# Ten zero products at launch, and another order of TensorE and ScalarE in the last eight slots

## The diff under test

TensorE multiplies the zeroed tile `rows` with itself ten times before it waits for the first loads; the result in `ps_o` is not used. From slot 72 on, ScalarE and TensorE leave their general order for a `last_slot` each. TensorE multiplies the LSTM first, then the plain layer, and where no gate products are left (slots 76 to 79) it takes the plain layer's next input products ahead of turning the LSTM's result. ScalarE takes the LSTM's tanh first; in slots with the second half of a gate pair it seeds the LSTM accumulator from the stored half and directly from `ps_k`, and stores the other half after the hidden state.

```diff
--- before.py
+++ after.py
@@ -32,6 +32,10 @@
 LSTM = 14
 RNN3 = 16
 SLOTS = T + RNN3
+
+LAST = T + 8
+
+WARM = 10
 
 
 
@@ -410,6 +414,21 @@
                 wait(act, gates_done, t)
                 nc.scalar.activation(ps_lstm[:], gate_x[:, t % 3], ACT.Copy).then_inc(gate_seeded, 1)
 
+            def seed_gates_first_half(t):
+                act.wait_ge(gate_x_kept, 2 * (t // 2) + 1)
+                wait(act, gates_done, t)
+                nc.scalar.activation(ps_lstm[0:N], gate_x[0:N, t % 3], ACT.Copy)
+
+            def seed_gates_second_half(t):
+
+                act.wait_ge(gate_x_mm, t + 2)
+                nc.scalar.activation(ps_lstm[N:2 * N], ps_k[0:N], ACT.Copy).then_inc(gate_seeded, 1)
+
+            def keep_second_half(t):
+
+                wait(act, gate_seeded, t)
+                nc.scalar.activation(gate_x[N:2 * N, t % 3], ps_k[N:2 * N], ACT.Copy).then_inc(gate_x_kept, 1)
+
             def split_x2(i):
                 act.wait_ge(x2_done, i // 2 + 1)
                 wait(act, gate_x_mm, 2 * i)
@@ -523,6 +542,34 @@
                     last = nc.scalar.activation(g, g, ACT.Copy, scale=2.0)
                 last.then_inc(wh_doubled, 1)
 
+            def last_slot(slot):
+                v, t, w = step_of(slot, GATE_X), step_of(slot, LSTM), step_of(slot, LSTM - 1)
+                second = v is not None and v % 2 == 1
+                if v is not None and not second:
+                    split_x2(v // 2)
+                if t is not None:
+                    lstm_gates(t)
+                rnn_tanh_step(slot)
+                if slot + 1 < SLOTS:
+                    seed_rnn(slot + 1)
+                keep_hidden(slot)
+                if t is not None:
+                    lstm_tanh_c(t)
+                if second:
+                    seed_gates_first_half(w)
+                    seed_gates_second_half(w)
+                elif w is not None:
+                    seed_gates(w)
+                if t is not None:
+                    keep_h2(t)
+                if second:
+                    keep_second_half(v)
+                elif v is not None:
+                    keep_gate_x(v)
+                v = step_of(slot + 1, GATE_X)
+                if v is not None:
+                    seed_gate_x(v)
+
             def double_gate_bias():
                 act.wait_ge(ld_gate_bias, 16)
                 g = gate_bias[:, :, 2 * P:3 * P]
@@ -530,6 +577,9 @@
 
             seed_rnn(0)
             for slot in range(SLOTS):
+                if slot >= LAST:
+                    last_slot(slot)
+                    continue
                 rnn_tanh_step(slot)
                 if slot + 1 < SLOTS:
                     seed_rnn(slot + 1)
@@ -942,10 +992,31 @@
                                      start=(f == 0 and m == 0), stop=(f == F - 1))
                 last.then_inc(o_mm, 1)
 
+            pe.wait_ge(zeroed, 1)
+            for _ in range(WARM):
+                nc.tensor.matmul(ps_o[:, 0:D], rows[:, 0:P], rows[:], start=True, stop=True, skip_group_check=True)
             pe.wait_ge(ld_first, 64)
             prime(ps_rnn[:, 0:D], identity[:], rnn_w[0][:, 0, 0])
             rnn_inputs(0)
+            def last_slot(slot):
+                v, t = step_of(slot, GATE_X), step_of(slot, LSTM)
+                if t is not None:
+                    lstm_step(t)
+                rnn_step(slot)
+                turn_rnn(slot)
+                if v is not None:
+                    project_gates(v)
+                elif slot + 1 < SLOTS:
+                    rnn_inputs(slot + 1)
+                if t is not None:
+                    turn_lstm(t)
+                if v is not None:
+                    rnn_inputs(slot + 1)
+
             for slot in range(SLOTS):
+                if slot >= LAST:
+                    last_slot(slot)
+                    continue
                 rnn_step(slot)
                 t = step_of(slot, LSTM)
                 if t is not None:
```

## What the kernel has to compute

```python
x = x + _L0_cond_ref(x, cond, ...)   # next_h = tanh(prev_h @ Wh + x_t @ Wx + b), 64 steps
x = x + _L1_cond_ref(x, cond, ...)   # window attention with 16 heads of 64, then @ WO
x = x + _L2_cond_ref(x, cond, ...)   # LSTM:
    a = x_t @ Wx + b + prev_h @ Wh
    i, f, o, g = sigmoid(a0), sigmoid(a1), sigmoid(a2), tanh(a3)
    next_c = f * prev_c + i * g
    next_h = o * tanh(next_c)
x = x + _L3_cond_ref(x, cond, ...)   # like layer 0
```

## The kernel as it stood

| | before |
|---|---|
| time, median of 3 | 744.02 us |
| profiled execution | 744.87 us, span 743.1 us |
| PE busy, whole span | 688.1 us (93%) |
| PE busy, 40 to 640 us | 579.79 of 600.00 us, granted clock 1.00 |
| granted clock, 8 to 20 us, 20 to 40 us | 1.00, 1.00 |
| granted clock, 720 to 730 us, 730 to 744 us | 0.84, 0.62 |
| starts of the LSTM products (L838), slots 72 to 77 | 698.14, 703.93, 710.06, 715.91, 722.04, 728.21 us |
| VectorE's update at the end of slot 77 (L635) | 733.08 us |
| first tanh of the plain layer after it (L385), slot 78 | 735.75 us |
| last addition of slot 79 (L359), then its store | 739.71 us, 740.19 us |

### Profiler output for the unedited kernel

How to read it: one execution, slowest core, us unless ns; L and a number is a source line. 1 busy time by engine, 2 the same in 40 slices (tenths; PEclk the granted TensorE clock), 3 DMA queues, 4 the chain that set the end, 5 groups by cost and what they waited for, 6 DMA issues and landing times.

```text
span 743.1 us, 12936 instructions
## 1 busy us (share of the span) xinstructions
PE 688.1 (93%) x4217; PEld 471.5 (63%) x4217; DVE 587.9 (79%) x966; ACT 446.5 (60%) x1026; POOL 420.1 (57%) x452
## 2 busy tenths in 40 slices
PE   5867989999999999999999999999999999897985
PEld 2555757676666767676766767676766667564543
DVE  2679998988889897988888897988888897886221
ACT  3634365756666675757666665757566665655562
POOL 1138766755666565666566565765566675556001
PEclk9999999999999999999999999999999999999996
DMA  8932111111111121211111120212111111200000
GB/s 289 304 98 68 29 36 23 29 30 40 35 42 44 22 57 22 57 30 50 30 37 44 36 51 16 57 30 57 23 36 44 43 29 22 51 15 2 14 15 15
DMA packets 22114, 36.62 MB, mean 49 GB/s; under 512 B 3616, under 2 KB 11424, under 8 KB 21408
## 3 DMA queue, kind: packets, MB, share of 16 engines
q1 hardware_dynamic: 22048, 35.80, 18.0%
HBM read 13.76 MB, written 4.19 MB: 24 GB/s over the span
## 4 chain that ended last, share of the span: by engine, by line
PE 69%; DVE 11%; ACT 9%; issue 7%; DMA 3%; POOL 1%; SPq 0%; DVEq 0%; ACTq 0%; POOLq 0%
PE ps_lstm L838 14%; PE ps_k L859 7%; PE ps_k L861 6%; PE ps_k L860 6%; PE ps_rnn L809 4%; PE ps_rnn L816 4%; PE ps_o L859 4%; PE ps_o L860 4%; PE ps_o L861 4%; PE ps_att L901 3%; ACT gate_x L434 3%; PE ps_q L860 3%; PE ps_q L859 3%; PE ps_q L861 3%; DVE weighing L696 3%
## 5 line engine op out<-in xcount | busy, mean ns | idle before, releaser
L335 POOL TENSOR_TENSOR att<-relay_weight,relay_d 128x512 f32<-128x512 f32 x64 | 68.2, 1066 | 117.1 <-DVE relay_weight L663 109.9
L838 PE MATMUL ps_lstm<-lstm_wh,h 128*64 128x512 f32 x512 | 123.4, 603 | 10.0 <-ACT h L463 7.9
L696 DVE TENSOR_TENSOR weighing<-ps_q,key 128x1536 f32<-128x1536 f32 (+1 forms) x84 | 113.4, 1370 | 6.6 <-issue 2.8
L340 POOL TENSOR_TENSOR weighing<-weighing 128x512 f32<-128x512 f32 x64 | 86.0, 1343 | 56.2 <-DVE weighing L675 56.1
L675 DVE TENSOR_TENSOR weighing<-ps_w,key 128x1536 f32<-128x1536 f32 (+1 forms) x84 | 113.4, 1369 | 1.1
L703 DVE TENSOR_REDUCE score<-weighing 128x24 f32<-128x1536 f32 x64 | 112.2, 1753 | 2.2
L434 ACT ACTIVATE gate_x<-ps_k 64x512 f32<-64x512 f32 x128 | 75.9, 593 | 53.0 <-PE ps_k L861 52.1
L345 POOL TENSOR_TENSOR att<-weighing 128x512 f32<-128x512 f32 x64 | 82.1, 1282 | 9.5 <-POOL weighing L342 0.4
L342 POOL TENSOR_TENSOR weighing<-weighing,att 128x512 f32<-128x512 f32 x64 | 82.2, 1284 | 0.0
L385 ACT ACTIVATE rows<-ps_rnn 128x256 f32<-128x256 f32 (+1 forms) x80 | 27.2, 340 | 88.8 <-PE ps_rnn L816 88.6
L809 PE MATMUL ps_rnn<-rnn_w,X 128*64 128x256 f32 (+1 forms) x640 | 76.0, 361 | 0.4 <-ACT ps_rnn L397 0.4
(11 more groups left out here) (103 smaller groups left out, 1612.7 us busy)
## 6 DMA issues: line engine op xcount, KB each, us to landing
key<-key SPq DMA_DIRECT2D x128, 128.0 KB, 2.2
out<-X SPq DMA_DIRECT2D x16, 256.0 KB, 2.5
X<-x_in SPq DMA_DIRECT2D x10, 256.0 KB, 3.1
rnn_w<-rnn_in SPq DMA_DIRECT2D x2, 512.0 KB, 4.1
key<-wk_in SPq DMA_DIRECT2D x1, 1024.0 KB, 7.6
weighing<-wq_in SPq DMA_DIRECT2D x1, 1024.0 KB, 10.6
lstm_wh<-wv_in SPq DMA_DIRECT2D x1, 1024.0 KB, 12.2
X<-x_in SPq DMA_DIRECT2D x1, 1024.0 KB, 13.4
```

The costliest lines, as they stand in the source:

```text
L340: nc.gpsimd.tensor_tensor(mix[:, 0], mix[:, 0], mix[:, 1], ALU.add).then_inc(mix_pair, 1)
L696: last = nc.vector.tensor_tensor(prod[:, j:j + n], ps_q[:].unsqueeze(1).broadcast_to([P, n, HALF]), key[:, h, a:a + n], ALU.mult)
L838: last = nc.tensor.matmul(ps_lstm[half * N:(half + 1) * N], h2[:, k], lstm_wh[:, k, half], start=False, stop=(k == KT - 1), skip_group_che ...
```

## Expected

Bounds: at launch TensorE's lower clock, then the output weights' load; TensorE in the middle; the LSTM's own loop in the tail. Launch 0.5, tail 3.6 and clock 0.5 sum to 4.6 us: 739.4 us, range 737.6 to 741.3 us.

## On the chip

Faster: a run takes 1.3% less time than it did.

The changed kernel takes 734.22 us (median of four runs, 734.00 to 735.67) against 744.00 us: ratio 0.987, interval 0.9856 to 0.9885. It is faster by 9.8 us, over twice the forecast of 4.6 us.

What follows compares the result with a forecast made beforehand.

Steps and rivals of the forecast that it cites:

- Launch: Slots 0 to 2 end some 2.5 us sooner by an earlier clock; the output weights' load leaves about 0.5 us.
- Slots 72 to 75: LSTM's loop of 5.8 to 6.1 us shortens by 0.2 to 0.3 us each, plus 0.4 us once: about 1.2 us.
- The order in slots 76 to 79: Plain layer's products leave the loop from slot 76 to 77, 1.4 us; input products precede the turn after 77, 1.0 us.
- The clock in the tail: Denser slot 76 may keep the clock up: slot 77's LSTM products take 1.94 instead of 2.87 us; half counted, 0.5 us.
- The slower side: Ten zero products at the lower level delay the first real product by 5 us, low clock in tail: 746 us; slower 0.02.

## Review

### Why the direction was right and the size wrong

The main cause of the 9.8 us: ScalarE no longer stores the gate products (input products of the LSTM's later steps) ahead of the LSTM's hidden state, on which the next LSTM products wait. With these copies alone behind the hidden state, TensorE's order old and no zero products, the kernel took 738.32 against 743.03 us. Of these 4.7 us, 2.2 us are the shorter slots 72 to 75 in the profile, and 2.5 us lie behind them, where TensorE then stayed longer at its upper level. TensorE's order adds to that only with ScalarE's: both orders without the zero products took 735.25 against 743.68 us, with every product of slots 76 to 79 at the upper level. Below, a slot is one pass of the loop, which takes one time step of each layer, and the tail is the time from the start of slot 72's LSTM products to the end of the span.

- **Launch, forecast 0.5 us: the mechanism was right.** The forecast was that the raised clock helps slots 0 to 2 by some 2.5 us and that the wait for the output weights takes nearly all of it. With the zero products alone the lead was 3.60 us at slot 3, more than forecast, and 0.22 us at slot 4, and ScalarE waited 5.22 us for the weights. The time was 742.46 against 743.68 us, a ratio whose interval (0.9967 to 1.0006) holds 1. What is left depends on when the load lands, which the forecast held fixed: the tanh of slot 4 starts 2.05 us after the landing with zero products and 2.71 us before, which makes 0.66 us at an equal landing. The Trainium skill's page "TensorE: Matmul & The Clock Gate" (What's actually happening) says that the lower level is the default and that activity releases it; the trace agrees, with the eight products of the attention's relay keys at 1.94 instead of 3.68 us behind 6.14 us of zero products.
- **Slots 72 to 75, forecast 1.2 us with the 0.4 us of slot 72: wrong, they gave 3.6.** The step that failed was "the gate products still lie between the two turns on TensorE, so the new order saves only 0.2 to 0.3 us each". A turn puts a layer's result the other way round for its next products. The gate products do lie there, but before the change they cost nothing: TensorE idled 0.69 us ahead of the LSTM's turn, waiting for VectorE. The time was lost behind the turn, where ScalarE spent 1.19 us on storing the gate products and 0.60 us on the seed before it copied the hidden state. Starts of the LSTM products were 5.79 to 6.13 us apart before, 5.42 to 5.43 us with the copies alone moved (2.2 us over the four slots), and 5.02 to 5.33 us with TensorE's order too (1.0 us more). Besides, slot 72's products start 0.44 us sooner, since the plain layer's hidden products no longer stand before them. Only after the change do the gate products hold the loop up: slots 73 and 75, where a seed waits for them, take 5.33 and 5.32 us, slots 72 and 74 5.02 and 5.06 us.
- **The order in slots 76 to 79, forecast 2.4 us: right in place, but priced at the lower level.** The plain layer's input and hidden products left the loop from slot 76 to 77 and the input products left the path behind slot 77. I took their prices, 0.99, 1.12 us and the like, from stretches where the clock was low. In a kernel with the old orders, TensorE's gaps in slots 76 to 79 were filled with ten products of unused results, so that the clock stayed up: slot 76 took 5.47 us and the rest 11.93 us; with both orders 4.93 and 11.46 us. So the order itself gives 1.0 us, or 0.8 us if the 0.2 us that the fill takes in slots 78 and 79 are left out.
- **The clock in the tail, forecast 0.5 us: mis-sized.** I counted half of the LSTM products of slot 77 (1.94 for 2.87 us). But the plain layer's products around them were low as well (0.99 and 1.12 instead of 0.66 us): filling the gaps in the old order, with nothing else changed, took the tail of the profile from 44.96 to 41.30 us and the time from 743.03 to 740.90 us. Executions of the kernel before differ in this: among 14 on one chip, one with a mean granted clock of 0.997 took 740.86 us, and the ten at 0.986 and 0.987 took 743.06 to 744.95 us.
- **The sum.** In the profiles: 2.2 us from the copies and 1.0 us from TensorE's order in slots 72 to 75, 0.44 us at slot 72, 3.66 us from the clock and 1.0 us from the order in slots 76 to 79 make 8.3 us, against 4.1 us forecast for them. By the medians both orders alone gave 8.4 us; the term of the clock is taken from an execution near the slow end of the times before (744.87 us) and is smaller in the median one. In the profile of the changed kernel 2.5 us of lead come on top, 1.26 of them because the weights landed earlier in that execution; its median is 1.0 us below that of both orders alone, which is not clear of the noise.
- **The slower side, 746 us from zero products that hold up the first real one: did not come.** The first real product starts at 7.60 us against 7.67 us. There was a slower side elsewhere: TensorE's order with ScalarE's old one took 749.62 us, because the LSTM's tanh then queues behind that of the plain layer, which TensorE now finishes last (2.95 us from the start of the LSTM products to their tanh, against 1.99 us); in one slot the LSTM products fell to the lower level besides (3.27 us).

What stays open: in slot 76 with the copies alone moved, TensorE idled 2.09 us before the turn as it did before the change, and the products behind that gap still ran at the upper level there (0.66 us) but not before (0.99 us). Which activity keeps the clock up was not settled. Nor was an execution tried in which the new orders run with the clock forced low.

### What to carry to other kernels

In a recurrent loop look at what each engine does between the end of one step's chain and the start of the next: here copies that could come later stood ahead of the copy that the next step waited for, and moving them alone gave 4.7 of the 9.8 us. Turn the order of two engines together, since the producer's new order with the consumer's old one made the kernel slower (749.62 us). Where the granted clock falls in a thin tail, price each term at both levels, and remember that a lead won ahead of a load is given back at the wait for it.

### What the runs showed of the hardware

- Products with unused results bought time: ten of them in TensorE's gaps kept the granted clock at 1.00 between 725 and 735 us, where it was 0.68 and 0.84 without them, and cut 2.1 us at no other change.
- The same instructions behind the same idle time ran at either level. In slot 70, behind 2.46 us of waiting for POOL, four products of 128x128 took 1.08 us in the profile of the kernel before (granted clock 0.86 from 672 to 677 us and 0.80 from 677 to 682 us) and 0.66 us in that with the zero products alone (1.00), which is worth 1.0 us of span.
- The granted clock is listed as 1.00 in the first 20 us before the change, yet the same eight products took 3.68 us there and 1.94 us behind zero products. At the launch the level is read from the durations.
- The same load of the output weights ended at 24.92 and 26.62 us with zero products, and at 25.06 to 26.18 us in five profiles without them (in a sixth it was there by 24.57 us, before ScalarE came to it). With the zero products the tanh of slot 4 followed it, at 26.97 and 28.67 us, so a launch bound by a load varies by 1.7 us from this alone.
- A copy of 64 rows of 512 numbers takes ScalarE 0.59 us, one of 128 rows 0.60 us, so the two half copies cost two whole ones. The Trainium skill's page "ScalarE: Activation LUTs" (What ACT_TABLE_LOAD costs) gives one element per cycle and lane plus a fixed part; the trace agrees in that halving the rows saves nothing.
